# Second cross-attention: the order of exp-tile and PV matmuls on TensorE

## The diff under test

`use_probs` for the key tiles of the preceding group now stands directly behind each `exp_scores`, one tile of each in turn. In the last group of a unit (`ss == 3`), where the maximum of the next unit is transposed into an `ex` bank, the order stays as it was. The matmuls and their number, the semaphores and the other engines' programs are the same.

```diff
--- before.py
+++ after.py
@@ -1492,6 +1492,12 @@
                                              ident[64:128, 64:128])
                 mm.then_inc(s_vf, 1)
 
+            def probs_behind(i, v, ss, j):
+                if ss > 0 and unit_in(i, v):
+                    use_probs(i, v, 3 * ss - 3 + j)
+                if ss == 0 and unit_in(i, v - 1):
+                    use_probs(i, v - 1, SLOTS - 3 + j)
+
             def body(i):
                 for v in range(UPI):
                     b, u = v // UB, v % UB
@@ -1499,9 +1505,11 @@
                         w, pair = v + (ss + LEAD) // NSS, (ss + LEAD) % NSS
                         if unit_in(i, w):
                             max_scores(i, w, pair)
-                        if unit_in(i, v):
-                            for j in range(3):
+                        for j in range(3):
+                            if unit_in(i, v):
                                 exp_scores(i, v, 3 * ss + j)
+                            if ss != 3:
+                                probs_behind(i, v, ss, j)
                         if (u, ss) in KV_AT and batch_in(i, b + 2):
                             project_kv(i, b, KV_AT[u, ss])
                         if (u, ss) in T_AT and batch_in(i, b + 1):
@@ -1509,10 +1517,8 @@
                         if ss == 3 and unit_in(i, v + 1):
                             transpose_max(i, v + 1)
                         for j in range(3):
-                            if ss > 0 and unit_in(i, v):
-                                use_probs(i, v, 3 * ss - 3 + j)
-                            if ss == 0 and unit_in(i, v - 1):
-                                use_probs(i, v - 1, SLOTS - 3 + j)
+                            if ss == 3:
+                                probs_behind(i, v, ss, j)
 
             iterations(pe, body)
             for j in range(3):
```

## The computation

```
def gqa_forward(hidden_state, ctx, mask, Wq, bq, Wk, bk, Wv, bv, Wo, bo, gamma, beta):   # second layer
    q = hidden_state @ Wq + bq          # 32 sequences x 56 queries x 256
    k = ctx @ Wk + bk                   # 32 x 1500 keys, 8 heads of 8
    v = ctx @ Wv + bv
    q = q.reshape(b, l, KVH, GROUPS, HD).transpose(0, 2, 3, 1, 4)   # 8 x 4 = 32 query heads
    scores = jnp.einsum('bkgld,bksd->bkgls', q, k) * scale
    scores = scores + mask[:, :, None, :, :]
    attn = jax.nn.softmax(scores, axis=-1)
    out = jnp.einsum('bkgls,bksd->bkgld', attn, v)
...
```

## The kernel as it stood

| | |
|---|---|
| median of 3 runs | 3604.39 us (3602.02 to 3611.12) |
| the profiled execution | 3614.1 us, span 3612.2 us |
| PE busy, of the span | 3257.2 us (90%) |
| DVE, ACT, POOL busy | 2021.0, 1454.4, 1403.1 us |
| PV matmuls (L1463), 128 rows | 12288 instructions, 403.4 us busy |
| exp tiles (L1438 and L1441) | 552.6 and 553.0 us busy |
| max matmuls (L1424) | 431.0 us busy |

### One profiled run, no edit

The page is one execution under the profiler, slowest core; times in us unless marked ns, Lnnn a source line. Parts: engine busy times, 40 slices in busy tenths (PEclk is TensorE's granted clock), DMA queues, the critical chain, the costliest instruction groups (busy, mean ns, idle before and its releaser), DMA issues. The chain is left out here.

```text
span 3612.2 us, 112747 instructions
## 1 busy us (share of the span) xinstructions
PE 3257.2 (90%) x43360; PEld 1963.7 (54%) x43360; DVE 2021.0 (56%) x4800; ACT 1454.4 (40%) x3126; POOL 1403.1 (39%) x1106
## 2 busy tenths in 40 slices
PE   2899989898989999968579999999999999999977
PEld 1465656555655566646335555555555555555546
DVE  4444434343434444424257777676767767777745
ACT  0233333333333333410035555555555555555540
POOL 0654545353544455300054444443434344444400
PEclk7999999998999999978879999999999999999996
DMA  5676656566656666531234433343333334333332
GB/s 133 150 166 152 159 130 158 135 152 146 153 131 161 142 168 150 113 96 41 72 109 107 108 94 99 102 109 87 100 108 96 99 96 109 92 100 105 74 80 84
DMA packets 309869, 421.41 MB, mean 117 GB/s; under 512 B 177160, under 2 KB 212616, under 8 KB 309320
## 3 DMA queue, kind: packets, MB, share of 16 engines
q1 hardware_dynamic: 249944, 396.77, 44.5%
q10 hardware_dynamic: 59376, 17.11, 2.3%
HBM read 159.22 MB, written 25.69 MB: 51 GB/s over the span
## 5 line engine op out<-in xcount | busy, mean ns | idle before, releaser
L1402 DVE CUSTOM_DVE_ANT_0 a_mx<-a_mx,a_mask_f 128x500 f32<-128x500 f32 x1536 | 1001.1, 709 | 451.1 <-PE a_mx L1424 444.9
L1350 ACT ACTIVATE a_probs<-a_ex 128x448 f32<-128x448 f32 x1536 | 726.7, 545 | 641.6 <-PE a_ex L1441 641.3
L988 DVE TENSOR_REDUCE a_neg_max<-a_mx 128x1 f32<-128x1500 f32 x256 | 440.5, 1721 | 675.0 <-PE a_mx L1012 675.0
L1441 PE MATMUL a_ex<-a_stack_q,a_stack_k 112*128 112x224 bf16 x3072 | 553.0, 261 | 0.0
L1438 PE MATMUL a_ex<-a_i,a_stack_m 120*128 120x448 bf16 x1536 | 552.6, 360 | 0.3 <-ACT a_stack_q L1358 0.3
L936 ACT ACTIVATE a_probs<-a_ex 128x448 f32<-128x448 f32 x768 | 363.2, 548 | 438.4 <-PE a_ex L1024 437.8
L1424 PE MATMUL a_mx<-a_stack_k,a_stack_q 48*128 48x500 bf16 x1536 | 431.0, 380 | 46.2 <-DVE a_pair_max L1402 17.8
L1078 PE MATMUL a_pj<-a_ctxt,a_w_sb 128*128 128x512 f32 (+1 forms) x768 | 374.9, 611 | 60.4 <-DVE a_identb L957 38.6
L1064 PE MATMUL a_pj<-a_w_sb,a_ctxt 128*128 128x256 f32 (+1 forms) x1536 | 404.4, 408 | 18.8 <-issue 10.0
L1463 PE MATMUL a_pv<-a_probs,a_v_sb 128*9 128x112 f32 x12288 | 403.4, 261 | 0.0
L1441 PEld LDWEIGHTS a_ex<-a_stack_q,a_stack_k 112*128 112x128 bf16 x3072 | 304.1, 99 | 147.4 <-issue 5.8
(11 more groups left out here) (138 smaller groups left out, 3634.6 us busy)
## 6 DMA issues: line engine op xcount, KB each, us to landing
a_stack_k<-a_k_parts SPq DMA_DIRECT2D x384, 375.0 KB
a_ctxt<-in_ctx_t SPq DMA_DIRECT2D x64, 1500.0 KB, 7.0
a_stack_k<-a_mask_p SPq DMA_DIRECT2D x128, 328.1 KB
a_stack_k<-a_k_parts SPq DMA_DIRECT2D x768, 46.9 KB
a_mask_f<-in_amask SPq DMA_DIRECT2D x64, 328.1 KB
o_t<-a_ot_sb ACTq DMA_DIRECT2D x192, 56.0 KB, 2.3
l_ot<-o_t SPq DMA_DIRECT2D x4, 1792.0 KB, 9.4
a_kmask<-in_kmask SPq DMA_DIRECT2D x32, 187.5 KB, 6.4
```

The lines of the kernel that those rows point to most:

```text
L988: nc.vector.tensor_reduce(neg_max[w % 2][:, pair:pair + 1], mx[:, :, 0:CH], AX.XY, ALU.max, negate=True).then_inc(s_mxd, 1)
L1350: nc.scalar.activation(probs[(3 * ss + j) % NP][:], ex[j][:, 0:COLS], ACT.Exp).then_inc(s_exp, 1)
L1402: nc.vector.tensor_tensor_reduce(out=mx[c][:, 0:CH], in0=mx[c][:, 0:CH], in1=mask_f[x][:, c * CH:(c + 1) * CH], scale=1.0, scalar=-3.40282 ...
L1441: mm = nc.tensor.matmul(bank[:, g * 4 * LQ:(g + 1) * 4 * LQ], stack_k[s][0:ROWS_EXP, g, keys], stack_q[s][0:ROWS_EXP, 4 * g:4 * g + 4, 0:L ...
```

## On the chip

The edit cost 4.3% of the run time.

The changed kernel takes 3760.52 us (median of 4, 3753.57 to 3769.84) against 3607.76 us for the kernel before in the same comparison: 1.0434 times as long, 95% interval 1.0406 to 1.0462. That is 153 us more. The profiled execution took 3753.57 us.

A forecast was written before the change was run, and what follows sets the result against it. PE was taken to bound the second attention. Two added round trips in 384 groups would cost 146 to 192 us, with under 15 us won through DVE, giving 3,765 us, range 3,690 to 3,815; slower 90%.

The forecast's parts named there:

- What bounds the kernel: Second attention: PE sets the pace, 97 to 99% busy; separating PV matmuls frees at most 28 us of waits.
- The price of a turn: PE between exp tiles and PV: 0.09 to 0.10 us out, 0.16 back; a round trip costs 0.2 to 0.26 us.
- The sum: Two more round trips in each of 384 groups add 146 to 192 us; nothing is removed.
- give-back: DVE gets a little more room for its reductions in the second attention, worth under 15 us.
- The prediction's strongest way to fail: Gaps belong to the groups' pace (semaphore wait or bank-change drain) and vanish, as do DVE's and unexplained waits: about 3,590 us.

The follow-up runs named there:

- the wide run: Kernel before and changed kernel with each tile's four PV matmuls replaced by one of 72 weight columns on the undivided array: 3598.70 us grouped, 3605.87 interleaved.
- interleaved wide kernel: Changed kernel with one fp32 PV matmul of 72 weight columns on the undivided array per tile: 3605.87 us, 0.9993 times the kernel before.

## Looking back

### Why the kernel became slower, and why the prediction held

The main cause: PE pays about 0.1 us each time it turns between matmuls that cut its array differently, and the change adds four such turns (two round trips) in 384 of the 512 groups. The exp tiles use the undivided array, the PV matmuls four quarters of its columns, side by side. A group of three key tiles, from its first exp tile to the max matmuls behind its PV, took 1.95 us with one round trip, 2.17 with two and 2.40 with three. With a PV matmul of 72 weight columns on the undivided array in place of the four small ones (same fp32 and same 112 streamed columns, but only a part of the products), the interleaving cost 7 us (3598.70 to 3605.87) instead of 153.

**What bounds the kernel.** The prediction said that PE sets the pace in the second attention and that no wait is there to be won but 28 us. Right. PE stayed at 98% busy or more, and of the waits from 2000 to 3400 us the 14.6 us for DVE went, while the 13.7 us of unexplained time stayed at 12.9.

**The price of a turn.** The prediction read it from distances between starts in one group: 0.29 us from exp to PV where 0.19 to 0.20 would do, and 0.16 us for the turn back from PV. It called a round trip 0.2 to 0.26 us and multiplied by 0.19 to 0.25. Measured in the groups it is 0.22 to 0.23 us, near the middle of both. The 0.16 was too much. It let the next matmul follow 0.02 us behind the start of the last PV instruction of a tile, but PV tiles in one stretch take 0.19 us each (two last 0.57 us, one 0.38), so that three take 0.57 of the 0.69 us up to the max matmuls, and the turn back costs 0.12. In the changed kernel an exp tile starts 0.31 us behind the PV tile ahead of it, 0.12 for the turn again. The two turns cost 0.10 and 0.12. The durations of single matmuls could not have shown any of this: a PV matmul lasts 261 ns before and 263 after.

**The sum.** It said 146 to 192 us added, and under 15 taken back by DVE. The groups give 384 x 0.45 = 173 us for the turns. Three more terms come to that.

The give-back was larger than it said. The idle time before the max matmuls that goes to DVE fell from 17.8 us to 0.5. By the lengths of whole groups it is some 24 us: in 61 groups, the last ones of a unit where they also hold a piece of projection or of the value transposes, it took 1.00 (31 groups) and 1.26 us (30 groups) on average from the first max matmul behind them to the next exp tile, and takes 0.74 after the change.

In 62 groups the value transposes (64 rows) used to stand between exp and PV and now stand right ahead of the max matmuls (48 rows, in the same half of the array's rows). That turn is free: transposes to max takes 0.30 us, transposes to PV took 0.39. That is 62 x 0.09 = 6 us less. The lines are of the timelines of PE, first of the changed kernel and then of the kernel before:

```profile
2621.36 0.46 PE L1491 MATMUL a_pj<-a_ident,a_kv 64*128 64x64 f32 x4
2621.66 0.80 PE L1424 MATMUL a_mx<-a_stack_k,a_stack_q 48*128 48x500 bf16 x3
```

```profile
2625.68 0.46 PE L1491 MATMUL a_pj<-a_ident,a_kv 64*128 64x64 f32 x4
2626.07 0.76 PE L1463 MATMUL a_pv<-a_probs,a_v_sb 128*9 128x112 f32 x24
```

In 60 groups a piece of the key and value projection (128 rows, 128 weight columns) stands there. It used to follow the exp tiles without a turn and now follows PV, a fifth turn. Such a group grew from 3.68 us (2635.79 to 2639.47) to 4.31 (2644.53 to 2648.84), by 0.63 and not 0.45, which is 60 x 0.18 = 11 us more. A turn explains about 0.1 of the 0.18; the rest is open.

173 - 24 - 6 + 11 = 154, against 153 measured. That the forecast of 3,765 us came within 5 us is in part luck: the prediction had none of the last two terms, and its give-back was too small. From the first exp tile to the last PV matmul the second attention took 1649.9 us before (1851.5 to 3501.4) and 1795.3 after (1843.7 to 3639.0): 145 us more in the two profiled executions.

**Not the data type.** The prediction named no cause for the turn, only two kinds of matmul. The tempting one is fp32 against bf16. With PV in bf16 too, in stretches with granted clock 1.00, the group took 1.51 us grouped and 1.93 interleaved: 0.42 for two round trips, nearly all of the 0.45. And the trace of the kernel before has the reverse case, a change of type between matmuls that are both narrow. The transposes of the maximum are bf16 with 3 weight columns, the PV matmuls fp32 with 9, and they don't just follow without a gap, they run into each other. Its timeline of PE:

```profile
2607.95 0.33 PE L1450 MATMUL a_ex<-a_identb,a_neg_parts 128*3 128x128 bf16 x3
2608.07 0.28 PE L1463 MATMUL a_pv<-a_probs,a_v_sb 128*9 128x112 f32 x3
2608.12 0.22 PE L1450 MATMUL a_ex<-a_identb,a_neg_parts 128*3 128x128 bf16 x1
```

**Not the number of small matmuls.** In the wide run the number of matmuls a tile fell from four to one along with the shape. But the same four transposes, ahead of a PV of 72 weight columns, are followed by a turn of about 0.1 us, where ahead of the PV of 9 they are followed by none. And the turns between max matmuls (half of the rows) and exp tiles (120 rows), both bf16 on 128 columns, cost about 0.10 us in the trace of the kernel before as well, with no small matmul on either side. So a cut by rows is paid like one by columns.

The Trainium skill says in "TensorEngine Tiling (Array Packing)", under Key Properties, that changing the tiling mode, and not just the tile, drains TensorE. All the turns above agree with that rule, with about 0.1 us for each as this case's traces have it. That the array is really empty in between is not shown here.

**What a turn looks like in a trace.** Within matmuls of one cut the weights of the next are loaded while PE still works: in the kernel before an exp tile's load starts at 2610.26 and its matmul at 2610.36. At a turn both start together. In the changed kernel this PV load starts at 2617.91, the same time as its first matmul:

```profile
2617.91 0.12 PEld L1463 LDWEIGHTS a_pv<-a_probs,a_v_sb 92*9 92x9 f32 x8 [0.18 <-ACT a_probs L1350]
```

In the interleaved wide kernel the load starts 0.09 us ahead of its matmul, which follows at 2609.39:

```profile
2609.30 0.24 PEld L1462 LDWEIGHTS a_pv<-a_probs,a_v_sb 128*72 128x72 f32 x2
```

The head start that is lost is about as long as the price of a turn. Whether the late load is the whole price or only goes with it was not separated.

**The rival, a wait.** The prediction's strongest way to fail was that the gaps belong to waits, to the pace of the groups or to the change of bank, and vanish (3,590 us). After the change the list of the weight loads' waits did name ACT's exponentials for 186 us, where it had named them for 40. With 12 tiles for the exponentials and PV working two groups behind, the kernel took 3761.96 us, the same as the changed one, and the list still named them for 185 us. The interleaved wide kernel alternates between the same banks for exp tiles and PV and pays nothing. The gap belongs to the turn, and the wait was a label on it: the load starts late, and ACT's was the last semaphore event ahead of it.

### What to carry to other kernels

On PE, matmuls that cut the array in the same way belong together. Count the turns between shapes (all columns against quarters, all rows against half of them) and price each at the distance between starts that the trace shows beyond that within a run of one shape, here 0.1 us. Count them in the groups that hold other matmuls too, as these change neighbours. Interleaving pays only where it ends a wait that the trace shows on PE's critical work; here there was none to end. A weight load that starts together with its matmul, and not ahead of it, marks such a turn in the timeline. That PV on the undivided array made the turns free is no advice to use it: it left out most of the products, and with all of them it would stream four times the columns, an estimated 0.77 us a tile in place of 0.19, far more than the turns cost.

### What the runs showed of the hardware that was not expected

A cheaper matmul lowered the granted clock. With PV in bf16, PE has less to stream per group (1.51 us against 1.95 from exp tiles to max matmuls at the full clock), but the granted clock from 2200 to 2600 us fell from 0.98 to 0.80, a mean of stretches at the full 2.4 GHz and at 1.2 GHz. The profiled execution took 3677.4 us, more than the 3609.78 us (median) with fp32 PV in the same comparison. The interleaved bf16 kernel had 0.85 in the same stretch.

What PE did before the clock fell stands in the trace. The faster PE catches up with DVE: its max matmuls waited 52.9 us for it from 2000 to 3400 us, against 14.6 us with fp32 PV. One such wait of the grouped bf16 kernel, the stretch that it lies in and the one behind it:

```profile
1983.00 0.38 PE L1424 MATMUL a_mx<-a_stack_k,a_stack_q 48*128 48x500 bf16 x1 [1.16 <-DVE a_pair_max L1402]
```

```profile
1980.00:1985.00 5.00, 3.33 (x30) 1.55 (x29) 4.96 (x12) 1.42 (x3) 1.94 (x1) 1.00 0.33 79
1985.00:2016.00 31.00, 31.00 (x172) 13.49 (x169) 15.90 (x50) 13.45 (x27) 12.90 (x5) 0.51 0.40 104
```

PE was busy for 3.33 of 5.00 us at granted clock 1.00, and then the clock was 0.51 for 31 us. The Trainium skill says in "TensorE: Matmul & The Clock Gate", in the part on what is actually happening, that the gate follows how busy PE has been; this fall behind a wait agrees with it. No run changed the waits alone, so that they are what brings the clock down is likely here and not isolated.
